# Summing attention over keys in transposed form, with the output weight applied behind it

### What is the reference?

```python
def run_head(hp):                      # 4 heads, each with its own stream x
    wq, bq_, wk, bk_, wv, bv_, wo, bo_, g, b = hp
    x = enc_input                      # the same for all heads; (4, 512, 128)
    for l in range(L):                 # 4 layers
        xn = _layernorm(x, g[l], b[l])
        q = xn @ wq[l] + bq_[l]
        k = xn @ wk[l] + bk_[l]
        v = xn @ wv[l] + bv_[l]
        scores = jnp.einsum('bqd,bkd->bqk', q, k) * scale
        scores = jnp.where(mask3 == 0, NEG_INF, scores)
        a = jax.nn.softmax(scores, axis=-1)
        o = jnp.einsum('bqk,bkd->bqd', a, v) @ wo[l] + bo_[l]
        x = x + o
    return x
h = _layernorm(heads.mean(0), final_scale, final_bias)
h = h + attention(_layernorm(h))       # softmax(x x^T) x
h = h + experts(_layernorm(h))         # 16 experts, top 1, capacity 153
```

### What was edited?

The stationary operand of the sum over keys becomes z itself, whose column 0 holds ones, and prob moves through, 512 columns at a time; the sum comes out transposed, is copied to SBUF, and is the stationary operand of four products with the folded value-output matrix. The values product, val and its copy, the copy zT and the rewriting of one row of th go away. Z is normalised on ScalarE instead of VectorE, with a shift worked out on GpSimd; the units of layer 0 share four norms and four turned z. The output matrix is taken relative to its column 0, so column 0 of X stays as it was, and carries the sum of the exponentials. The loop is written out, the update of X stands two steps behind its unit, head sums on GpSimd are spread over the last twelve units, and some buffers share memory.

```diff
+        def has_norm(u):
+            return 0 <= u < B or H * B <= u < NU
...
-        def run_steps(step):
-            def run(eng):
-                for g in (-1, 0):
-                    for j in range(B):
-                        step(g, j)
-                with eng.Fori(1, NG - 1) as g:
-                    for j in range(B):
-                        step(g, j)
...
+        STEPS = range(-4, NU + 2)
...
# TensorE
-            def times_values(u, kc):
-                at_least(pe, exp_done, NC * n + kc + 1)
-                for c in range(NC):
-                    mm = pe.matmul(OB[c // 2][:, c % 2, :], prob[kc][:, c * P:(c + 1) * P],
-                                   val[b][:, kc, :], start=(kc == 0 and c % 2 == 0), stop=(kc == NC - 1),
-                                   skip_group_check=True)
-            def values(u):
-                for c in range(NC):
-                    mm = pe.matmul(XB[:, c * P:(c + 1) * P], zT[b][:, c * P:(c + 1) * P], wvo[:, :],
-                                   start=True, stop=True)
+            def sum_keys(u, kc):
+                pe.wait_ge(exp_done, NC * u + kc + 1)
+                if kc == 0:
+                    at_least(pe, tsum_ready, u)
+                pe.matmul(TT[:, :], z[norm_of(u) % (2 * B)][:, kc, :], prob[u % 2 * NC + kc][:, :],
+                          start=(kc == 0), stop=(kc == NC - 1)).then_inc(av_done, 1)
+            def output(u):
+                pe.wait_ge(tsum_ready, u + 1)
+                pe.wait_ge(wvo_ready, u // B + 1)
+                at_least(pe, x_updated, u)
+                for c in range(NC):
+                    mm = pe.matmul(OT[:, c, :], tsum[:, c * P:(c + 1) * P], wvo[u // B % 2][:, :], start=True, stop=True)
+                mm.then_inc(out_ready, 1)
...
+            def step(n):
+                now, nxt, nxt2, last, last2 = n, n + 1, n + 2, n - 1, n - 2
+                if is_unit(now): scores(now, 0)
+                if is_unit(nxt): rough_scores(nxt, 0)
+                if is_unit(nxt): rough_scores(nxt, 1)
+                if pair_of(n, 3) is not None: fold_1(pair_of(n, 3), norms_to(nxt))
+                if pair_of(n, 2) is not None: fold_2(pair_of(n, 2), norms_to(nxt))
+                if is_unit(last2): output(last2)
+                if is_unit(last): sum_keys(last, 0)
+                if is_unit(nxt): rough_scores(nxt, 2)
+                if is_unit(now): scores(now, 1)
+                if is_unit(nxt): rough_scores(nxt, 3)
+                if is_unit(last): sum_keys(last, 1)
+                if has_norm(nxt2): turn_z(nxt2)
...
+                if is_unit(now): scores(now, 2)
+                if is_unit(nxt): inject(nxt)
+                if is_unit(last): sum_keys(last, 2)
+                if is_unit(now): scores(now, 3)
+                if is_unit(nxt2): project(nxt2)
...
+                if is_unit(last): sum_keys(last, 3)
...
# ScalarE
+            def normal_z(u):
+                i = norm_of(u)
+                act.wait_ge(shift_done, i + 1)
+                at_least(act, av_done, NC * (u - 2 * B + 1))
+                for c in range(NC):
+                    ins = act.activation(z[i % (2 * B)][:, c, 1:P], X[:, u // B % H, u % B, c * P + 1:(c + 1) * P], ACT.Identity,
+                                         scale=rstd[i % 2][:, c:c + 1], bias=shift[i % 2][:, c:c + 1])
+                ins.then_inc(z_ready, 1)
+            def copy_sums(u):
+                act.wait_ge(av_done, NC * (u + 1))
+                at_least(act, out_ready, u)
+                act.copy(tsum[:, :], TT[:, :]).then_inc(tsum_ready, 1)
+            def step(n):
+                now, nxt2, nxt3, last = n, n + 2, n + 3, n - 1
+                if is_unit(now): exps(now, 0)
+                if pair_of(n, 3) is not None: copy_fold_1(pair_of(n, 3))
+                if pair_of(n, 2) is not None: copy_fold_2(pair_of(n, 2))
+                if has_norm(nxt3): normal_z(nxt3)
+                if is_unit(now): exps(now, 1)
+                if has_norm(nxt2): z_high(nxt2)
...
+                if is_unit(now): exps(now, 2)
+                if is_unit(now): exps(now, 3)
+                if is_unit(nxt2): t_high(nxt2)
...
+                if is_unit(last): copy_sums(last)
...
# VectorE
+            def step(n):
+                nxt, nxt2, nxt3, nxt4, last2 = n + 1, n + 2, n + 3, n + 4, n - 2
+                if is_unit(nxt): maxima(nxt, 0)
+                if is_unit(nxt): maxima(nxt, 1)
+                if pair_of(n, 2) is not None: low_weights(pair_of(n, 2))
+                if is_unit(last2): update(last2)
+                if n == NU - 1: encoder_output(0)
+                if is_unit(nxt): maxima(nxt, 2)
+                if is_unit(nxt): maxima(nxt, 3)
+                if has_norm(nxt2): z_low(nxt2)
...
+                if is_unit(nxt): t_low(nxt)
+                if n < 0: embed(n + B)
+                if has_norm(nxt4): z_stats(nxt4)
+                if has_norm(nxt4): z_moments(nxt4)
...
# GpSimd
+            def z_factors(u):
+                i = norm_of(u)
+                m, v, r = mv[i % 2], veps[i % 2], rstd[i % 2]
+                pool.wait_ge(mv_ready, i + 1)
+                pool.tensor_tensor(v[:, :], m[:, :, 1], eps_in[:, :], ALU.add).then_inc(veps_ready, 1)
+                at_least(pool, z_ready, i - 1)
+                pool.tensor_scalar(negmean[i % 2][:, :], m[:, :, 0], -1.0, None, ALU.mult)
+                pool.wait_ge(veps_ready, i + 1)
+                pool.tensor_tensor(r[:, :], v[:, :], half[:, :], ALU.pow).then_inc(rstd_ready, 1)
+                pool.wait_ge(rstd_ready, i + 1)
+                pool.tensor_tensor(shift[i % 2][:, :], negmean[i % 2][:, :], r[:, :], ALU.mult).then_inc(shift_done, 1)
```

More of the change, by code:

```diff
@@ L147, in tower @@
         g_lo = sb("g_lo", [P, P], F32R)
-        wvo = sb("wvo", [P, P])
+        wvo_raw = sb("wvo_raw", [P, P])
+        wvo = [sb(f"wvo{i}", [P, P]) for i in range(2)]
         stats = [sb(f"stats{i}", [P, NC, 6]) for i in range(2)]
@@ L153, in tower @@
         rstd = [sb(f"rstd{i}", [P, NC]) for i in range(2)]
-        z = [sb(f"z{i}", [P, NC, P]) for i in range(2)]
-        zT = [sb(f"zT{i}", [P, S]) for i in range(4)]
+        negmean = [sb(f"negmean{i}", [P, NC]) for i in range(2)]
+        shift = [sb(f"shift{i}", [P, NC]) for i in range(2)]
+        z = [sb(f"z{i}", [P, NC, P]) for i in range(2 * B)]
         zh = [sb(f"zh{i}", [P, S], F32R) for i in range(4)]
@@ L159, in tower @@
         tl = [sb(f"tl{i}", [P, S], F32R) for i in range(2)]
[L160 removed]
         mcol = sb("mcol", [P, NC], BF16)
[L162 removed]
+        prob = [sb(f"prob{i}", [P, S]) for i in range(2 * NC)]
+        tsum = sb("tsum", [P, S])
         rsum = sb("rsum", [P, NC])
         h0 = sb("h0", [P, B, S])
+        wave = h0
         h1 = sb("h1", [P, NT, P])
@@ L170, in tower @@
         x3 = sb("x3", [P, NT, P])
+        ids_b = x3[0:V, :, :].rearrange("p j d -> p (j d)").bitcast(I32)
+        zT = sb("zT", [P, B, S])
+        mask_b = zT[:, :, :].rearrange("p b s -> p (b s)").bitcast(I32)
+        val = [sb(f"val{i}", [P, NC, P + 1]) for i in range(4)]
+        onehot = [t[0:V, :, :].rearrange("p c d -> p (c d)")[:, 0:S] for t in val]
         x3_0 = sb("x3_0", [P, NT])
@@ L229, in tower, with is_unit, norm_of, norms_to @@
         pool_chain = sem("pool_chain")
[L230 to L247, removed]
+        def is_unit(u):
+            return 0 <= u < NU
+        def has_norm(u):
+            return 0 <= u < B or H * B <= u < NU
+        def norm_of(u):
+            return u % B if u < H * B else u - (H - 1) * B
+        def norms_to(u):
+            return min(u + 1, B) if u < H * B else norm_of(u) + 1
+        def pair_of(n, at):
+            gw = (n + at) // B
+            return gw if (n + at) % B == 0 and 1 <= gw < NG else None
         def at_least(eng, s, n):
-            if not isinstance(n, int) or n > 0:
+            if n > 0:
                 eng.wait_ge(s, n)
[L254 to L259, removed]
-        def run_steps(step):
-            def run(eng):
-                for g in (-1, 0):
-                    for j in range(B):
-                        step(g, j)
-                with eng.Fori(1, NG - 1) as g:
-                    for j in range(B):
-                        step(g, j)
[L270 to L273, removed]
+        STEPS = range(-4, NU + 2)
         def encode_turns(eng, after, b):
@@ L302, in load_pair @@
                     v = w.rearrange("h l a b -> (h l) a b")
[L303 to L320, removed]
-            load_pair(0)
-            run_steps(step)(sp)
+                    sp.dma_start(w_raw[:, k, :], v[i, :, :]).then_inc(ld_w, 16)
+                sp.dma_start(bo_row[:, :], bo.rearrange("h l d -> (h l) d")[i:i + 1, :]).then_inc(ld_w, 16)
+            sp.dma_start(mask_b, mask.rearrange("b s -> (b s)").unsqueeze(0).to_broadcast([P, B * S])).then_inc(ld_mask, 16)
+            load_pair(0)
+            sp.dma_start(ew[:, :, :], expert_w.rearrange("e f d -> f e d")).then_inc(ld_tail, 16)
```

(156 more changed lines are left out.)

369 lines of the change are left out of this document (108 added, 261 removed).

### What does the profiler show before the change?

How to read it: one execution, slowest core, us unless ns; L and a number is a source line. 1 busy time by engine, 2 the same in 40 slices (tenths; PEclk the granted TensorE clock), 3 DMA queues, 4 the chain that set the end, 5 groups by cost and what they waited for, 6 DMA issues and landing times.

```text
span 791.8 us, 17078 instructions
## 1 busy us (share of the span) xinstructions
PE 767.9 (97%) x5035; PEld 653.5 (83%) x5035; DVE 601.4 (76%) x2251; ACT 439.4 (55%) x783; POOL 141.6 (18%) x275
## 2 busy tenths in 40 slices
PE   4899999999999999999999999999999999989998
PEld 3688888888888888888888888888888888867886
DVE  7978777777777777777777777777777778886896
ACT  2365555555555555555556555555555555556752
POOL 4132211111111111111111111111111108131000
PEclk9999999999999999999999999999999999999999
DMA  6210000000000000000000000000000000000000
GB/s 195 87 47 14 2 15 0 13 0 13 0 13 0 13 0 13 0 13 0 13 0 13 0 13 0 13 0 10 3 1 13 0 0 1 1 1 1 15 20 20
DMA packets 14694, 11.49 MB, mean 15 GB/s; under 512 B 1648, under 2 KB 12464, under 8 KB 14512
## 3 DMA queue, kind: packets, MB, share of 16 engines
q1 hardware_dynamic: 14432, 10.71, 4.4%
q10 hardware_dynamic: 240, 0.52, 0.2%
HBM read 7.02 MB, written 1.05 MB: 10 GB/s over the span
## 4 chain that ended last, share of the span: by engine, by line
PE 89%; DVE 9%; issue 1%; POOL 1%; ACT 0%; DMA 0%; SPq 0%; DVEq 0%
PE bank L369 27%; PE bank L398 9%; PE bank L382 8%; PE bank L358 7%; PE bank L356 7%; PE bank L357 7%; PE bank L390 3%; PE bank L416 2%; PE bank L583 2%; PE bank L584 2%; PE bank L407 2%; PE bank L409 2%; PE bank L408 2%; PE bank L585 2%; PE bank L427 1%; DVE stats L854 1%
## 5 line engine op out<-in xcount | busy, mean ns | idle before, releaser
L369 PEld LDWEIGHTS bank<-val,prob 128*128 128x128 f32 x2048 | 257.9, 191 | 14.1 <-ACT prob L642 0.3
L848 DVE CUSTOM_DVE_ANT_0 bank<-bank,key_mask 128x512 f32<-128x512 f32 x256 | 173.9, 709 | 119.3 <-PE bank L382 119.0
L369 PE MATMUL bank<-val,prob 128*128 128x129 f32 x2048 | 259.3, 275 | 0.0
L642 ACT ACTIVATE prob<-bank,key_bias 128x512 f32<-128x512 f32 x256 | 175.9, 687 | 103.7 <-PE bank L358 94.6
L382 PE MATMUL bank<-zh,th 128*128 128x512 f32 x256 | 117.0, 487 | 1.5 <-ACT th L681 0.8
L356 PE MATMUL bank<-th,zh 128*128 128x512 f32 x256 | 108.8, 425 | 0.0
L681 ACT ACTIVATE th<-bank,some_key 128x512 fp32r<-128x512 f32 x64 | 44.0, 688 | 111.5 <-PE bank L409 111.5
L358 PE MATMUL bank<-th,zl 128*128 128x512 f32 x256 | 101.0, 395 | 0.0
L357 PE MATMUL bank<-tl,zh 128*128 128x512 f32 x256 | 100.6, 393 | 0.0
L1139 POOL TENSOR_TENSOR veps<-mv,eps_in 128x4 f32<-128x4 f32 x64 | 13.0, 203 | 461.4 <-DVE mv L859 461.4
L398 PE MATMUL bank<-wvo,zT 128*128 128x128 f32 x512 | 76.0, 293 | 1.2 <-ACT zT L660 1.2
(11 more groups left out here) (163 smaller groups left out, 1043.0 us busy)
## 6 DMA issues: line engine op xcount, KB each, us to landing
X<-X SPq DMA_DIRECT2D x4, 768.0 KB, 3.8
mask_b<-in_mask_BS_i SPq DMA_DIRECT2D x1, 1024.0 KB, 4.5
w_raw<-in_L_tok_Wq SPq DMA_DIRECT2D x16, 64.0 KB
w_raw<-in_L_tok_Wk SPq DMA_DIRECT2D x16, 64.0 KB
w_raw<-in_L_tok_Wv SPq DMA_DIRECT2D x16, 64.0 KB
w_raw<-in_L_tok_Wo SPq DMA_DIRECT2D x16, 64.0 KB
out_h<-acc_out SPq DMA_DIRECT2D x16, 64.0 KB, 1.5
ids_b<-in_x ACTq DMA_DIRECT2D x1, 256.0 KB, 3.4
```

What stands on the lines that cost most here:

```text
L369: mm = pe.matmul(OB[c // 2][:, c % 2, :], prob[kc][:, c * P:(c + 1) * P], val[b][:, kc, :], start=(kc == 0 and c % 2 == 0), stop=(kc == NC ...
L642: act.activation(prob[kc][:, :], SC[kc % 2][:, :], ACT.Exp, bias=key_bias[:, b * NC + kc:b * NC + kc + 1]).then_inc(exp_done, 1)
L848: dve.tensor_tensor_reduce(out=sa, in0=sa, in1=key_mask[:, b, :], scale=1.0, scalar=-3e38, op0=ALU.add, op1=ALU.max, accum_out=mcol[:, c:c ...
```

### How fast was the old version?

| profiled execution | |
|---|---|
| span | 791.8 us (timed: 794.37 us) |
| TensorE products busy | 767.9 us, 97% |
| VectorE busy | 601.4 us, 76% |
| ScalarE busy | 439.4 us, 55% |
| GpSimd busy | 141.6 us, 18% |
| chain of waits, by engine | PE 89%, DVE 9%, issue 1%, POOL 1% |
| chain, sum over keys (L369) | 27% of the span |
| z normalised on VectorE (L902) | x256, 354 ns each |
| power on GpSimd (L1142) | x64, 1023 ns each |
| start of a sum over keys (L369 x16) to the next such | 403.61 to 413.56 us |

### What was expected?

The prediction took TensorE as the limit between opening and tail and summed 794.4 - 8 - 4 - 5 - 4 + 3 = 776 us, said as 778 because two terms may overlap; range 768 to 790 in 8 cases of 10.

### Faster or slower?

The edit saved 1.3% of the run time.

The kernel after takes 783.93 us (median of 4 runs, 783.71 to 784.10), the kernel before 794.34 us (793.99 to 794.63): ratio 0.9867, 95% interval 0.9853 to 0.9881, so 10.4 us less.

The account below looks back on a forecast made before the run.

Parts of the forecast that it names:

- The sum over keys gets 0.03 us per block shorter, 8 us: TensorE's sum over keys: two 512-column fp32 records span 1.02 us against 1.05 for eight narrow; 8 us less over 256 blocks.
- Twelve fewer turned z, 0.36 us each, 4 us: TensorE's turning of z: 0.36 us each, done 52 times in place of 64, so 4 us less.
- The first fp32r product behind an fp32 block costs 0.08 us more, one change fewer per unit, 5 us: TensorE's units: first fp32r product takes 0.31 us, later ones 0.23; four changes instead of five, 5 us less over 64 units.
- TensorE's records follow each other without gaps while every other engine waits for it: Between opening and tail: TensorE is the limit, with 89% of the chain of waits, so its stream prices the change.
- Three normalisations leave VectorE's chain in the opening, 4 us: Opening: three normalisations of 1.03 us move from VectorE to ScalarE and the values product leaves the chain; 4 us less.
- The tail loses some 3 us, since the last update comes late behind VectorE's other work: Tail: the last update comes two steps late, behind other VectorE work; some 3 us more.
- ScalarE's wait for moments, power and shift could hold TensorE, 21 us: Strongest way to slower: TensorE held 0.4 us in each of 52 units, 21 us added, about 799 us; slower 0.13.

### Why was the prediction right?

The prediction was a gain of 16 us, to 778 us within 768 to 790; it came to 10.4 us and 783.9. That the gain lies in TensorE's stream was right. Of the terms of the sum two came, 8 us for the wider sum over keys and 4 us for fewer turned z. Two did not: 5 us for fewer changes of type were nothing, and in the opening, instead of 4 us gained, 0.8 was lost. The tail lost 13.4 us and not 3. These misses come to some 20 us; 7.3 us of waits that the sum did not hold, and smaller gains in the units, made up for somewhat more than half. So it is in part luck that the time fell inside the range.

**The main cause.** TensorE's stream in the units became shorter by three things, each measured by an edit of its own. The sum over keys in wide products saves 8.0 us (put back into narrow ones, the kernel takes 791.9 us, single runs 790.3 to 793.5). Waits of TensorE for VectorE's row maxima, which the new order of the steps removes, were worth 7.3 us (the old kernel with only those two waits given room takes 787.1 us). Sharing the norms of layer 0 saves 4.2 us (done for every unit again, the kernel takes 788.1 us). Together 19.5 us; 9 of them are lost again, nearly all in the tail, where VectorE's order costs 8.4 us (with the last two updates moved ahead the kernel takes 775.5 us).

A steady pair of four units shows that little else counts there. It takes 40.98 us in the kernel before, 40.46 with the two waits given room, 40.40 in the kernel after with narrow sums and 39.86 in the kernel after. All that differs between the second and the third (the loop written out, z on ScalarE, a lighter VectorE, one change of type fewer) comes to 0.06 us, all told.

**The sum over keys gets 0.03 us per block shorter, 8 us: right.** Two wide fp32 records stood in the tail of the old kernel, 1.02 us against 1.05 for eight narrow ones. The price per block was small enough to doubt; 8.0 us measured, and 8.25 over units 0 to 59 in the traces.

**Twelve fewer turned z, 0.36 us each, 4 us: right in the sum.** 4.2 us measured. The trace gives 0.45 each, 5.35 us in layer 0; some of it came back behind the units, so that the sum fits so closely is partly chance.

**The first fp32r product behind an fp32 block costs 0.08 us more, one change fewer per unit, 5 us: wrong.** The number of changes is worth nothing that these runs show: with five a plain unit took 9.77 to 9.82 us (the old kernel with the two waits given room), with four 9.82 (the kernel after with narrow sums). The fp32 block gives back what the record behind it takes: eight fp32 records take 0.81 us alone, sixteen in a row 1.70. I had read one side of the boundary only.

**TensorE's records follow each other without gaps while every other engine waits for it: the step that failed for the steady part.** A plain unit, one without folds of weights, held about 0.15 us in which TensorE waited for a maximum: its third and fourth rough score took 0.70 us together, where 0.55 is the price of two such products elsewhere. The products' own rows hide it, since their records overlap; it stands in the rows of the weight loads. From the kernel before's list of waits (us in total, times, longest):

```profile
PEld bank L416 <- DVE mcol L848: 18.3, 48, 1.4
PEld bank L382 <- DVE mcol L848: 12.9, 60, 0.7
```

L382 are the rough scores, L416 the injection of the maxima. Of the two only the rough scores' wait was lost time there. The injection came 0.32 or 0.33 us behind the last score product in all units but the first, and in the kernel after, where the last maximum is done 1.1 us ahead of it, it is 0.33 too. It turned into a real wait (0.43 or 0.45) only when the rough score's was taken away. The Trainium skill, "Perfetto Trace Analysis", section "Identifying the Most-Contended Engine", says that matmul busy time is no good measure of how close a kernel is to the roofline, because matmuls are pipelined; the trace agrees, as products were 97% busy and 7.3 us could still be had without less work. The new order takes the first two rough scores side by side at the start of a step and spreads the other two, so VectorE has room between them. Writing the loop out, alone, made the old kernel 4.2 us faster too and shortened the same place (0.70 to 0.64 us for two rough scores); the 0.06 us a pair above say that beside the two waits little of it is left.

**Three normalisations leave VectorE's chain in the opening, 4 us: wrong, +0.8 us.** The old kernel's chain held two of them and 2.01 us of the values product, so the 4 us were there and did leave. In their place came a longer chain through three engines (chain of waits, kernel after):

```profile
21.52 0.62 POOL wvo L1145
22.14 0.17 POOL veps L1151
...
22.50 1.02 POOL rstd L1155
...
23.59 0.21 POOL shift L1157
23.82 3.28 ACT z L620 x8
27.10 0.48 ACT zh L626
```

ScalarE normalises the second sequence before it splits the first, 3.28 us for both, where VectorE had taken 1.03 for one. And GpSimd, which now also works on the folded output weights (wvo), comes to the factors of the first sequence's norm behind them: the moments were ready at 17.68 us, the factors begin at 22.11, where the kernel before began them at 17.47. No run takes the two apart.

**The tail loses some 3 us, since the last update comes late behind VectorE's other work: the mechanism right, the size far off.** The part from unit 60 on lost 13.4 us. The update of unit 62 stood behind an encoder output that waits for GpSimd, TensorE waited 4.16 us for it, and behind that wait its granted clock was 0.50 for 10 us and 0.85 for the next, so that eight output records took 2.05 us instead of 1.05. Moving the two updates ahead gave 8.4 us of it back and kept the clock at 1.00. What is left, 4.9 us, is put down to the bare sum, copy and output of the last units, which no run takes apart; some 1.6 us of it the first four units had saved, as they have no earlier unit's sum and output to do.

**ScalarE's wait for moments, power and shift could hold TensorE, 21 us: it did not come.** Between 200 and 600 us ScalarE waits for nothing but TensorE, and a plain unit is 9.69 us long.

### What carries over to other kernels?

Where one engine fills the chain, look for its short waits in the rows of its weight loads, check by the starts of the products which of them are lost time (0.15 us a unit at the rough scores, nothing at the injection), and follow them after the edit: a wait that is removed in one place may stand at the next (4.6 us for one, 7.3 for both). When work is put one or two steps later in a pipeline, price the end as its own stage: write down what each engine's program has ahead of the last units' work, since there nothing covers it. And a cost read at a boundary between two kinds of product is only known when both sides of the boundary are read.

### What did the runs show of the hardware?

Four plain fp32 products of 128 columns cost 0.03 us more than one of 512 columns, though they need eight weight loads in place of two: nearly all of the loads lie under the products (from the kernel after with narrow sums to the kernel after the busy time of the loads fell from 650.6 to 517.2 us, at a gain of 8 us). A block of eight narrow fp32 records took 0.81 us ahead of an fp32r product and 0.89 ahead of another such block, so of the 0.09 us that the first fp32r product behind a block costs more 0.08 are given back. A wait of TensorE of 4.16 us at the last output product was followed by a granted clock of 0.50; one of 0.68 us at the same place, with the updates moved ahead, was not.
